# Gated linear attention in a fused decoder kernel: a loop over four batches, rebuilt as one pipeline of 16 units with pair products in four row strips

## The chip, the cores and the metric

The kernel runs on one core of one Trainium2 chip. A core has five engines that this case speaks of: TensorE (PE, with its weight loads as PEld), VectorE (DVE), ScalarE (ACT), GpSimd (POOL) and SyncE (SP), which here only issues transfers. The metric is the device time of one execution in microseconds (us). All data are float32.

## The reference, cut to what matters

The program is two decoder layers of mixed parts, over `x` of 4 batches x 512 tokens x 512 features. The change concerns the first part only, gated linear attention (GLA) with 16 heads, and how the MLP behind it gets its input. Cut to that:

```python
xn = rmsnorm(layernorm(x), ln1_w)              # 4 x 512 x 512
q = xn @ Wq;  k = xn @ Wk * 32 ** -0.5         # 16 heads of 16 channels
gk = log_sigmoid(xn @ Wkg1 @ Wkg2 + bkg2) / 16 # decay, per token and channel
v = xn @ Wv;  g = xn @ Wg + bg                 # 16 heads of 32 channels
def step(S, inp):
    qt, kt, vt, gt = inp
    S = S * jnp.exp(gt)[..., None] + kt[..., None] * vt[..., None, :]
    ot = jnp.einsum('bhk,bhkd->bhd', qt, S)
    return (S, ot)
Sf, o = jax.lax.scan(step, S0, (qh, kh, vh, gh))
o = silu(g) * normalised_per_head(o)
y = layernorm(x) + o @ Wo                      # then a gated MLP, and more parts
```

## The kernel before

The scan is done in blocks of 128 tokens (`TJ` = 4 blocks in a batch). Heads are padded from 16 to 32 channels, so 4 heads fill the 128 partitions: one **unit** is 4 heads of one batch, all 512 tokens, and there are `KD` = 4 units in a batch, 16 in all. Inside a block the attention matrix `A_` (keys on partitions, queries along the free axis, one 128x128 matrix for each head and block) is built in seven levels, `LEVELS` = 1, 2, 4 to 64. At width w the queries in the second half of each run of 2w tokens meet the keys of its first half. A level of a unit is

- **ACT, line 438**: spreads the queries of that level into `qb`, which holds a head's queries on that head's 32 partitions and zeros on the others (four copies of 32 partitions);
- **TensorE, line 370**: `pairs`, four products of 128 keys x 256 columns (4 heads x 64 queries), contracted over all 128 partitions;
- **DVE, line 481**: two predicated copies of 128x512 from PSUM into `A_`;
- **POOL, lines 518, 519 and 525**: the decays of that level are multiplied into the queries and keys, and merged in pairs for the next level.

PSUM has 8 banks. A unit uses four, its products alternate between two pairs of banks, and two units go side by side (`u` = 0, 1). After the seven levels the keys are transposed (line 381), and a chain over the four blocks carries the state and forms the output (lines 392 to 403 on TensorE, 495 to 499 on DVE, 448 on ACT).

Around this stands a loop over the batches, `nc.Fori(0, B)`. Each turn runs, with a barrier of all engines between them: the norms (`layernorm_T`), the projections `v` and `g` (line 302), two pairs of units (each first makes the gate, `q` and `k`, lines 341 and 345), and the head norm with the output projection (lines 539 to 580), which leaves its rows in `o_all` in SBUF. Before the loop all weights are loaded (`load_all`), with `Wq` and `Wk` scattered by the transfer itself into their padded form. After it comes the MLP: its weights and its first norm start at lines 602 and 651.

Of the kernel before, what the change touches and what calls it, by code (L numbers as in the profile page):

```python
# [15 lines left out]
ALU = mybir.AluOpType  # L16
ACT = mybir.ActivationFunctionType
# [176 lines left out]
def gla_layer(nc, C, W):  # L194
# [4 lines left out]

    H, KH, VH, F = 16, 16, 32, 1408
    FM = F // P
    x, ps, ident = C.x, C.ps, C.ident
    with ExitStack() as ctx:
        def sb(name, shape, dt=F32):
            return ctx.enter_context(nc.sbuf_tensor("g_" + name, shape, dt))

        S = Signals(nc, ctx, ["g_ld"])
        Sb = Signals(nc, ctx, LN_SIGNALS + ["r1_rstd", "r1_tr", "r1_xr"])  # L210
        Sf = Signals(nc, ctx, ["f_w0", "f_w1", "f_w2", "f_w2nd", "f_ss", "f_rstd", "f_xr", "f_tr", "f_xT", "f_h", "f_s", "f_g",
                               "f_y", "f_x", "f_o"])
        Sc = Signals(nc, ctx, ["c_gp", "c_p", "c_v", "c_vb"])
        St_ = [Signals(nc, ctx, [f"t{u}_{n}" for n in TILE_SIGNALS], TILE_SIGNALS) for u in range(2)]
        Sn = Signals(nc, ctx, ["n_sq", "n_rs", "n_sg", "n_o", "n_tr", "n_trc", "n_y", "n_g"])
        xa = sb("xa", [P, TJ, D])
        C.xn = xa
        C.xr = sb("xr", [P, TJ, D])
        ln1 = sb("ln1", [P, KD])
        ln2 = sb("ln2", [P, KD])  # L220
        xT = sb("xT", [P, KD, L])
# [4 lines left out]
        o_all = sb("o_all", [P, NT, D])  # L226
        with ctx2:
            wq = sa("wq", [P, KD, D])
# [28 lines left out]
            S.fresh()
            with nc.Block() as blk:
                @blk.vector
                def _(dve):  # L260
                    dve.memset(wq[:, :, :], 0.0)
                    dve.memset(wk[:, :, :], 0.0)
                    dve.memset(wkg2[:, :], 0.0)
                    dve.memset(qb[:, :, :, :, :], 0.0)
                    dve.memset(bkg[:, :], 0.0)
            pairs = [(pad(w[:, :, :])[:, k, :, 0:KH],
                      W[n].rearrange("(k p) (h c) -> p k h c", p=P, c=KH)[:, k])
                     for w, n in ((wq, "L0_attn_Wq"), (wk, "L0_attn_Wk")) for k in range(KD)]
            pairs += [(wkg2[:, :].rearrange("p (h c) -> p h c", c=32)[:, :, 0:KH],
                       W["L0_attn_Wkg2"].rearrange("p (h c) -> p h c", c=KH))]  # L270

            pairs += [(bkg[32 * i:32 * i + KH, :], W["L0_attn_bkg2"][i]) for i in range(4)]
            pairs += [(wkg1[:, :, :], rows(W["L0_attn_Wkg1"])), (wv[:, :, :], rows(W["L0_attn_Wv"])),
                      (wg[:, :, :], rows(W["L0_attn_Wg"])), (wo[:, :, :], rows(W["L0_attn_Wo"])),
                      (bg[:, :], everywhere(W["L0_attn_bg"])), (ln1[:, :], W["L0_attn_ln1_w"]),
                      (ln2[:, :], W["L0_attn_ln2_w"]), 
                      (masku[:, :, :], W["c_masku"]), (bdm[:, :], W["c_heads"])]
            load_all(nc, S, pairs, "g_ld")
            clear_rows(nc, C, 0)
            with nc.Block() as blk:  # L280
                @blk.vector
                def _(dve):
                    dve.tensor_scalar(bkgn[:, :], bkg[:, :], -1.0, None, ALU.mult)

            with nc.Fori(0, B) as b:
# [39 lines left out]
                for t0 in range(0, KD, 2):  # L325
                    for s in St_:
                        s.clear()
# [2832 lines left out]
```

## Time and profile before

| | |
|---|---|
| runs shown | 5860.91, 5862.16, 5872.87 us; median 5862.16 us |
| the profiled execution | 5863.14 us, of which the span of the trace is 5861.1 us |
| busy in the span | PE 5294.3 us (90%), DVE 2819.9 (48%), ACT 2286.6 (39%), POOL 2026.5 (35%) |
| mean granted TensorE clock | 0.943 of full speed |

The busy time of an engine is the time in which it has an instruction under way, and a busy TensorE is not one at its peak. The granted clock is either 1.00 (2.4 GHz) or 0.50 (1.2 GHz) at any moment; a number between is a mean over a stretch. A float32 product of the program appears as two instructions in the records. A duration of one instruction includes its way through the engine, so that instructions in a row start closer together than their durations.

### The profile page before, as it was taken

Reading aid. Unit: us, or ns where it says so; the run is one execution under the profiler, and the core shown is the slowest. Engines: PE = TensorE matmul, PEld = TensorE weight load, DVE = VectorE, ACT = ScalarE, POOL = GpSimd, SP = SyncE. Lnnn points to the kernel's source line nnn. Section 1 sums busy time; section 2 is a strip of 40 time slices with the busy share of each in tenths; the row PEclk is TensorE's granted clock in tenths of the full one; section 3 lists DMA queues with packets and bytes.
Section 4 is the critical chain, followed back from the end, with each engine's and each line's share of the span. In section 5 each row is a group of like instructions: output and inputs, shape, how many; then the busy total and the mean of one; then the engine's idle time right before and its main releaser. Section 6 shows DMA issues by size and latency. Waiting matters only on the chain. (4 is left out here: it accounts for less than half of the span.)

```text
span 5861.1 us, 100056 instructions
## 1 busy us (share of the span) xinstructions
PE 5294.3 (90%) x37850; PEld 3401.9 (58%) x37850; DVE 2819.9 (48%) x5936; ACT 2286.6 (39%) x5192; POOL 2026.5 (35%) x2917
## 2 busy tenths in 40 slices
PE   5696787999898999999999999999996999889998
PEld 2454554444444666666666666666664555567775
DVE  2443543012343666666666666666665666531112
ACT  3443442001213555545554555545552555511110
POOL 1231221000002555655555555655554433220002
PEclk9898898999898999999999999999998999989999
DMA  3000002000100000000000000000001000024553
GB/s 91 1 0 0 0 0 88 0 0 17 44 5 20 17 17 15 13 17 17 17 17 7 17 17 15 13 17 17 17 7 51 5 1 1 21 96 163 172 182 129
DMA packets 152873, 197.06 MB, mean 34 GB/s; under 512 B 36432, under 2 KB 105808, under 8 KB 152400
## 3 DMA queue, kind: packets, MB, share of 16 engines
q1 hardware_dynamic: 122368, 147.95, 8.0%
q10 hardware_dynamic: 24928, 26.19, 1.3%
q0 software_dynamic: 5120, 16.78, 0.9%
q8 instruction: 292, 4.78, 0.3%
q14 instruction: 165, 1.35, 0.1%
HBM read 154.06 MB, written 36.83 MB: 33 GB/s over the span
## 5 line engine op out<-in xcount | busy, mean ns | idle before, releaser
L1920 POOL TENSOR_TENSOR d_KQ<-d_KQ,d_dec 128x256 f32<-128x256 f32 x896 | 603.9, 695 | 613.0 <-PE ps L1449 572.9
L1379 PE MATMUL ps<-d_xT,d_wqkv 128*128 128x512 f32 x1536 | 706.8, 603 | 0.8 <-DVEq L1766 0.8
L1764 DVE SCALAR_TENSOR_TENSOR d_conv<-ps,d_cw,d_conv 128x509 f32<-128x509 f32 (+2 forms) x576 | 431.0, 748 | 57.9 <-issue 24.6
L1379 PEld LDWEIGHTS ps<-d_xT,d_wqkv 128*128 128x128 f32 x1536 | 276.7, 190 | 291.0 <-issue 277.5
L1789 DVE TENSOR_TENSOR d_M<-ps,d_maskf 128x256 f32<-128x256 f32 x448 | 190.7, 426 | 451.8 <-PE ps L1449 447.9
L1449 PE MATMUL ps<-d_KQ,d_kS 128*64 128x64 f32 x6656 | 295.1, 231 | 46.2 <-PEq L54 17.5
L1667 ACT ACTIVATE d_Y<-ps,d_rowm 128x256 f32<-128x256 f32 x256 | 115.7, 476 | 542.1 <-PE ps L1471 542.1
L1449 PEld LDWEIGHTS ps<-d_KQ,d_kS 128*64 128x64 f32 x6656 | 263.4, 143 | 107.0 <-issue 95.7
L2761 PE MATMUL ps<-e_xs,e_w 128*112 128x256 f32 x1472 | 321.5, 379 | 0.0
L1921 POOL TENSOR_TENSOR d_kS<-d_kS,d_dec 128x256 f32<-128x256 f32 x448 | 305.2, 681 | 0.0
L2761 PEld LDWEIGHTS ps<-e_xs,e_w 128*112 128x112 f32 x1472 | 260.5, 177 | 66.7 <-issue 11.3
L370 PE MATMUL ps<-ga_qb,ga_kS 128*128 128x256 f32 x896 | 229.6, 414 | 36.1 <-ACTq L440 35.1
L2841 ACT ACTIVATE e_sl<-ps 112x256 f32<-112x256 f32 x124 | 47.5, 383 | 527.7 <-PE ps L2761 527.7
L508 POOL TENSOR_TENSOR ga_qS<-ga_qS,ga_dec 128x512 f32<-128x512 f32 x16 | 20.3, 1269 | 627.0 <-ACT ga_dec L428 625.1
L1791 DVE COPY_PREDICATED d_A<-d_masku,ps 128x256 f32<-128x256 uint32 x448 | 230.8, 515 | 0.0
L370 PEld LDWEIGHTS ps<-ga_qb,ga_kS 128*128 128x128 f32 x896 | 177.8, 206 | 85.4 <-ACTq L440 60.8
L3051 POOL DMA_INDIRECT e_xn<-rows_out,e_posu x32 | 32.0, 999 | 564.0 <-DMA rows_out<-e_rows 534.4
L1559 PE MATMUL ps<-d_wo,d_kS 128*128 128x512 f32 x512 | 225.1, 592 | 0.4 <-DVE d_kS L1829 0.4
L2958 DVE TENSOR_TENSOR e_hT<-e_sl,ps 112x256 f32<-112x256 f32 x124 | 52.2, 421 | 349.3 <-PE ps L2761 349.3
L2775 PE MATMUL ps<-e_w,e_hT 112*128 112x512 f32 x496 | 217.8, 592 | 0.0
L481 DVE COPY_PREDICATED ga_A<-ga_masku,ps 128x512 f32<-128x512 uint32 x224 | 182.2, 891 | 68.2 <-PE ps L370 66.7
L2013 POOL TENSOR_SCALAR rstda<-mva 128x4 f32<-128x4 f32 x20 | 4.6, 229 | 589.9 <-DVEq L2006 589.9
(438 smaller groups left out, 11409.5 us busy)
## 6 DMA issues: line engine op xcount, KB each, us to landing
e_w<-in_L_ffn_w SPq DMA_DIRECT2D x46, 896.0 KB, 7.9
e_w<-in_L_ffn_w ACTq DMA_DIRECT2D x23, 896.0 KB, 6.8
d_bdec<-scratch SPq DMA_DIRECT2D x32, 512.0 KB, 4.7
e_xr<-rows_in SPq DMA_DIRECT2D x23, 512.0 KB, 3.9
rows_out<-e_rows SPq DMA_DIRECT2D x23, 512.0 KB, 6.3
rows_in<-zero SPq DMA_DIRECT2D x2, 4096.0 KB, 19.9
x<-in_x SPq DMA_DIRECT2D x4, 1024.0 KB, 9.4
g_w<-in_L_attn_W SPq DMA_DIRECT2D x4, 1024.0 KB, 8.3
```

Of the source, the lines that this page charges most:

```text
L370: mm = pe.matmul(ps[:, pair_bank(u, l, c // 2), a:a + 256], kS[:, u, P * c:P * c + P], qb[:, u, c, :, :].rearrange("p i t -> p (i t)"), st ...
L481: dve.copy_predicated(Av[:, :, :, 1, :], masku[:, l, :].unsqueeze(1).broadcast_to((P, 8, 64)).rearrange("p c (n r) -> p c n r", r=w), ps[: ...
L1379: mm = pe.matmul(ps[:, 4 + J % 2, :], wqkv[:, n, k, :], xT[:, k, t:t + L], start=(k == 0), stop=(k == KD - 1))
L1449: mm = pe.matmul(bank[r, :, r.start // 2:r.stop // 2], kS[:, q, cc + r.start:cc + r.stop], t2, start=True, stop=True)
L1559: pe.matmul(ps[:, n % 4, :], kS[:, q, tokens(n)], wo[:, :], start=True, stop=True).then_inc(S["r_y"], 1)
L1764: dve.scalar_tensor_tensor(out[:, 3 - t:L], src[:, 0:L - 3 + t], cw[:, n, bass.ds(head(u), 1), t], out[:, 3 - t:L], ALU.mult, ALU.add)
L1789: dve.tensor_tensor(second(M_[:, cs, :], w), packed(bank[:, :, 0, :], w), packed(maskf[:, l, :].unsqueeze(1).broadcast_to((P, TJ, 64)), w) ...
L1791: dve.copy_predicated(second(A_[:, u % 2, cs, :], w), packed(masku[:, l, :].unsqueeze(1).broadcast_to((P, TJ, 64)), w), packed(bank[:, :, ...
L1920: pool.tensor_tensor(kq2[:, i], kq2[:, i], D1.broadcast_to((P, nblk, w)), ALU.mult)
L1921: pool.tensor_tensor(kf, kf, D2.broadcast_to((P, nblk, w)), ALU.mult)
L2761: mm = pe.matmul(ps[0:FP, 2 * (c % 2) + q, 0:TS], wt[:, k, FP * m:FP * m + FP], rhs, start=(k == 0), stop=(k == KD - 1))
L2775: mm = pe.matmul(ps[:, 4 + j, :], hT[:, n % 2, m, P * j:P * j + P], w2[w][:, m, :], start=(m == 0), stop=(m == FM - 1))
```

## The change

The loop over the batches, its barriers and the side-by-side pair of units are gone. One block runs all 16 units in a row, `NU` = 16, unit n = 4b + t.

- **Pair products**: `kS` and `qS` are used as they are, in four row strips of 32 partitions, one for each head. A level is now 16 products of 32x128 against 32x64, and strip i writes bank i. `qb` and its ACT copies are gone. There is one set of banks for the products, so the products of a level wait for the masking of the level before.
- **Masking**: for the widths 1 to 16 DVE makes four predicated copies of 128x256; for 32 and 64 ACT copies the blocks without a mask (`mask`).
- **Scaling**: the queries are scaled on DVE ahead of its copies, the keys and the decays stay on POOL.
- **Items**: all the other products (T: transposes of the norm, L: gate rank, D: gate, Q, K, V, G: projections, O: transposes of the output, Y: output projection) are items of one order. `items(n, l)` says which come behind the pair products of which level; each takes one of three banks in turn. The gate, `q` and `k` of unit n+1 are made during unit n, the norm and projections of batch b+1 and the output of batch b-1 during batch b.
- **Loads and stores**: the weights are loaded packed and padded by POOL; the first norm no longer waits for them. The rows of each batch go out to DRAM (`C.o_all`), and the MLP stage loads them again.

The core of the diff (the removed lines are those of the functions above; indents halved):

```diff
+  def items(n, l):
+
+    b, t = divmod(n, KD)
+    out = []
+    if n + 1 < NU and l <= 2:
+      out.append((("D", n + 1), ("Q", n + 1), ("K", n + 1))[l])
+    if t == 1 and b >= 1:
+      if l == 0:
+        out += [("O", b - 1, k) for k in range(KD)]
+      elif l <= TJ:
+        out.append(("Y", b - 1, l - 1))
+    if t == 2 and b + 1 < B:
+      out += {3: [("T", b + 1, k) for k in range(KD)], 4: [("L", b + 1)], 5: [("V", b + 1, 0)],
+          6: [("G", b + 1, 0)]}.get(l, [])
+    if t == 3 and b + 1 < B and l < 6:
+      out.append(("VG"[l % 2], b + 1, 1 + l // 2))
+    return out
...
+  HEAD = ([("T", 0, k) for k in range(KD)] + [("L", 0), ("D", 0), ("Q", 0), ("K", 0)]
+      + [(a, 0, j) for j in range(TJ) for a in "VG"])
+  TAIL = [("O", B - 1, k) for k in range(KD)] + [("Y", B - 1, j) for j in range(TJ)]
+  ORDER = HEAD + [i for n in range(NU) for l in range(len(LEVELS)) for i in items(n, l)] + TAIL
+  MADE = {i: n + 1 for n, i in enumerate(ORDER)}
+  BANK = {i: 4 + n % 3 for n, i in enumerate(ORDER)}
+  BEFORE = {i: ORDER[n - 3] if n >= 3 else None for n, i in enumerate(ORDER)}
+  OF_DVE = "DGY"
+  TAKEN = {}
+  for i in ORDER:
+    TAKEN[i] = 1 + sum((o[0] in OF_DVE) == (i[0] in OF_DVE) for o in TAKEN)
+
+  def taken(i):
+    return "w_dve" if i[0] in OF_DVE else "w_act"
...
+          sp.dma_start(rawq, rows(W["L0_attn_Wq"])).then_inc(S["g_qk"], 16)
+          sp.dma_start(rawk, rows(W["L0_attn_Wk"])).then_inc(S["g_qk"], 16)
+          sp.dma_start(rawg, W["L0_attn_Wkg2"]).then_inc(S["g_qk"], 16)
+          sp.dma_start(wkg1[:, :, :], rows(W["L0_attn_Wkg1"])).then_inc(S["g_s"], 16)
+          sp.dma_start(ln1[:, :], W["L0_attn_ln1_w"]).then_inc(S["g_s"], 16)
+          sp.dma_start(ln2[:, :], W["L0_attn_ln2_w"]).then_inc(S["g_s"], 16)
...
+          sp.dma_start(wo[:, :, :], rows(W["L0_attn_Wo"])).then_inc(S["g_o"], 16)
+          clear_part(sp, C, 0)
+          for b in range(B):
+            sp.wait_ge(S["w_dve"], TAKEN[("Y", b, TJ - 1)])
+            sp.dma_start(dram[b], xa[:, b % 2, :, :]).then_inc(S[f"g_st{b % 2}"], 16)
+          for i in range(2):
+            sp.wait_ge(S[f"g_st{i}"], 16 * B // 2)
...
+          def pairs(n, l, w):
+            p = n % 2
+            if l == 0:
+              pe.wait_ge(S["q0"], n + 1)
+              if n >= 1:
+                pe.wait_ge(S["o_sb"], TJ * n)
+                pe.wait_ge(S["state"], (TJ - 1) * n)
+            else:
+              pe.wait_ge(S["q_scaled"], 7 * n + l)
+              pe.wait_ge(S["k_scaled"], 7 * n + l)
+              if l <= 5:
+                pe.wait_ge(S["masked"], 5 * n + l)
+              else:
+                pe.wait_ge(S["masked_act"], 2 * n + l - 5)
+            for c in range(TJ):
+              for i in range(4):
+                r = slice(32 * i, 32 * i + 32)
+                mm = pe.matmul(ps[:, i, 64 * c:64 * c + 64], kS[r, p, P * c:P * c + P],
+                       halves(qS[r, p, P * c:P * c + P], w)[1], start=True, stop=True)
+            mm.then_inc(S["pairs"], 1)
...
+          def states(n):
+            p = n % 2
+            b, t = divmod(n, KD)
+            hs = slice(P * t, P * t + P)
+            pe.wait_ge(S["k_scaled"], 7 * n + 7)
+            pe.wait_ge(S["q_scaled"], 7 * n + 7)
+            pe.wait_ge(S["masked_act"], 2 * n + 2)
+            for c in range(TJ):
+              mm = pe.transpose(ps[:, 0, P * c:P * c + P], kS[:, p, P * c:P * c + P], ident[:, :])
+            mm.then_inc(S["kt"], 1)
...
+          for i in HEAD[:8]:
+            item(i)
+          for i in HEAD[8:]:
+            item(i)
+          diagonal(0)
+          for n in range(NU):
+            for l, w in enumerate(LEVELS):
+              pairs(n, l, w)
+              for i in items(n, l):
+                item(i)
+              if l == 4 and n + 1 < NU:
+                diagonal(n + 1)
+            states(n)
+          for i in TAIL:
...
+          def mask(n, l, w):
+            act.wait_ge(S["pairs"], 7 * n + l + 1)
+            for k in range(0, P, 2 * w):
+              keys = slice(k, k + w)
+              op = act.copy(A_[keys, n % 2, :, k + w:k + 2 * w].rearrange("p (i c) s -> p i c s", c=TJ),
+                     ps[keys, 0:4, 0:4 * 64].rearrange("p i (c s) -> p i c s", s=64)[
+                       :, :, :, k // 2:k // 2 + w])
+            op.then_inc(S["masked_act"], 1)
...
+          gate_silu(0)
+          for n in range(NU):
+            b, t = divmod(n, KD)
+            m = n + 1
+            for l, w in enumerate(LEVELS):
+              if l >= 5:
+                mask(n, l, w)
+              for i in items(n, l):
+                if i[0] == "D":
+                  gate_abs(m)
+                elif i[0] not in OF_DVE:
+                  take(i)
+              if m < NU and l == 1:
+                gate_ln(m)
+              if m < NU and l == 2:
+                gate_exp(m)
+              if t == 0 and b >= 1 and l == 2:
+                head_squares(b - 1)
+              if t == 0 and b >= 1 and l == 4:
+                head_rstd(b - 1)
+              if t == 2 and b + 1 < B and l == 1:
...
+          def level(n, l, w):
+            p = n % 2
+            src = dec if l % 2 == 0 else dec2
+            nblk = L // (2 * w)
+            pr = src[:, p, 0:2 * nblk].rearrange("p (n a) -> p n a", a=2)
+            q2 = halves(qS[:, p, :], w)[1]
+            dve.wait_ge(S["pairs"], 7 * n + l + 1)
+            dve.tensor_tensor(q2, q2, pr[:, :, 0:1].broadcast_to((P, nblk, w)), ALU.mult
+                     ).then_inc(S["q_scaled"], 1)
+            if l >= 5:
+              return
+            for h in range(2):
+              Av = A_[:, p, 8 * h:8 * h + 8, :].rearrange("p (i c) (n a r) -> p i c n a r", c=TJ, a=2, r=w)
+              for i in range(2):
+                op = dve.copy_predicated(
+                  Av[:, i, :, :, 1, :],
+                  masku[:, l, :].unsqueeze(1).broadcast_to((P, TJ, 64)).rearrange(
+                    "p c (n r) -> p c n r", r=w),
+                  ps[:, 2 * h + i, 0:256].rearrange("p (c n r) -> p c n r", c=TJ, r=w))
+            op.then_inc(S["masked"], 1)
+            dve.drain()
...
+              level(n, l, w)
+              for i in items(n, l):
+                if i[0] in OF_DVE:
+                  take(i)
+              if m < NU and l == 1:
+                gate_sum(m)
+              if m < NU and l == 5:
+                diagonal(m)
+              if t == 0 and b >= 1:
+                if l == 0:
+                  head_mean(b - 1)
+                if l == 1:
+                  head_centre(b - 1)
+                if l == 3:
+                  head_square_sum(b - 1)
+                if l == 6:
+                  head_scale(b - 1)
+              if t == 1 and b + 1 < B and l == 5:
+                ln_stats(dve, C, S, b + 1)
+              if t == 2 and b + 1 < B and l == 0:
+                norm(b + 1)
+              if t == 2 and b + 1 < B and l == 2:
+                scaled(b + 1)
+            states(n)
+          head_mean(B - 1)
+          head_centre(B - 1)
+          head_square_sum(B - 1)
+          head_scale(B - 1)
...
+            p = n % 2
+            src, dst = (dec, dec2) if l % 2 == 0 else (dec2, dec)
+            nblk = L // (2 * w)
+            pr = src[:, p, 0:2 * nblk].rearrange("p (n a) -> p n a", a=2)
+            k1 = halves(kS[:, p, :], w)[0]
+            pool.wait_ge(S["pairs"], 7 * n + l + 1)
+            pool.tensor_tensor(k1, k1, pr[:, :, 1:2].broadcast_to((P, nblk, w)), ALU.mult)
+            pool.tensor_tensor(dst[:, p, 0:nblk], pr[:, :, 0], pr[:, :, 1], ALU.mult)
...
+          pool.memset(bkg[:, :], 0.0)
+          pool.drain().then_inc(S["g_zero"], 1)
+          pool.memset(wkg2[:, :], 0.0)
+          pool.memset(wq[:, :, :], 0.0)
+          pool.memset(wk[:, :, :], 0.0)
+          ln_rstd(pool, C, S, 0)
+          pool.wait_ge(S["g_qk"], 48)
+          pool.drain()
+          pool.tensor_copy(padded(wkg2[:, :]), packed(rawg))
+          for k in range(KD):
+            pool.tensor_copy(padded(wq[:, k, :]), packed(rawq[:, k, :]))
+            pool.tensor_copy(padded(wk[:, k, :]), packed(rawk[:, k, :]))
+          pool.wait_ge(S["g_s"], 16 * 10)
+          pool.tensor_scalar(bkgn[:, :], bkg[:, :], -1.0, None, ALU.mult)
+          pool.drain().then_inc(S["g_pad"], 1)
+          rms(0)
+          products(0)
...
+              level(n, l, w)
+              if m < NU and l == 3:
+                products(m)
+              if m < NU and l == 5:
+                queries(m)
+              if t == 1 and b + 1 < B and l == 6:
+                ln_rstd(pool, C, S, b + 1)
+              if t == 2 and b + 1 < B and l == 1:
+                rms(b + 1)
+            if t == 0 and b >= 1:
+              gated(b - 1)
+          gated(B - 1)
+
...
+        for b in range(B):
+          sp.dma_start(o_all[:, TJ * b:TJ * b + TJ, :], C.o_all.rearrange("(b j p) d -> b p j d", p=P, j=TJ)[b]
+                ).then_inc(Sf[f"f_oa{b}"], 16)
+          if b >= 1:
+            continue
+          load_group(sp, 0)
+        for g in (1, 2):
...
```

## Rows read from the trace of the kernel before

**Rows 1.** Windows by stage: busy us of each engine (instructions), granted clock, DMA share, GB/s.

```profile
16.30:49.30 33.00, 0.00 (x0) 0.00 (x0) 5.96 (x6) 0.14 (x1) 0.00 (x0) 1.00 0.83 157
...
124.50:906.90 782.40, 616.76 (x2436) 404.40 (x2436) 351.60 (x471) 348.04 (x739) 199.92 (x350) 0.87 0.00 0
906.90:943.90 37.00, 17.68 (x48) 9.27 (x48) 16.68 (x11) 5.51 (x8) 0.00 (x0) 0.72 0.00 0
```

**Rows 2.** Timeline of one level, late in a unit pair: start, us, engine, line, operation.

```profile
881.48 1.64 ACT L438 COPY ga_qb<-ga_qS 32x256 f32<-32x256 f32 x4 [0.52 <-PE ps L370]
...
883.15 1.31 DVE L481 COPY_PREDICATED ga_A<-ga_masku,ps 128x512 f32<-128x512 uint32 x2 [0.41 <-PE ps L370]
...
883.27 1.65 ACT L438 COPY ga_qb<-ga_qS 32x256 f32<-32x256 f32 x4 [0.15 <-PE ps L370]
```

**Rows 3.** Timeline of TensorE: products in row strips, square tiles and the whole array.

```profile
4632.99 1.13 PE L2208 MATMUL ps<-a_kT,a_qT 32*128 32x512 f32 x4
4632.99 0.30 PEld L2208 LDWEIGHTS ps<-a_kT,a_qT 32*128 32x128 f32 x4 [0.17 <-issue]
...
1958.27 1.15 PE L1471 MATMUL ps<-d_T,d_M 64*64 64x64 f32 x32
...
79.64 3.60 PE L302 MATMUL ps<-ga_wv,g_xT 128*128 128x512 f32 x8
...
72.66 0.30 PEld L302 LDWEIGHTS ps<-ga_wv,g_xT 128*128 128x128 f32 x2 [0.85 <-issue]
...
164.09 0.98 PE L403 MATMUL ps<-ga_v,ga_A 128*128 128x32 f32 x8
```

**Rows 4.** By line: predicated copies of 128x256, and of 128x512 at widths 1, 2.

```profile
L1791 DVE COPY_PREDICATED d_A<-d_masku,ps x6: 424/432/716, 1954.5 to 1969.2; 128x256 f32<-128x256 uint32 x6
...
L481 DVE COPY_PREDICATED ga_A<-ga_masku,ps x3: 1318/1345/1364, 128.4 to 130.7; 128x512 f32<-128x512 uint32 x3
```

**Rows 5.** Groups by line and shape, first 1000 us: busy us, mean ns | idle before.

```profile
L525 POOL TENSOR_TENSOR ga_kS<-ga_kS,ga_dec 128x256 f32<-128x256 f32 x112 | 76.1, 680 | 42.0 <-PE ps L370 30.6 <-issue 11.3
...
L470 DVE TENSOR_TENSOR ga_A<-ps,ident 128x2048 f32<-128x2048 f32 x16 | 35.8, 2282 | 0.0
...
L462 DVE TENSOR_TENSOR ga_dec<-ga_dec 128x512 f32<-128x512 f32 x16 | 10.3, 688 | 11.4 <-ACT ga_dec L418 11.4
...
L312 ACT COPY ga_v<-ps 128x512 f32<-128x512 f32 x16 | 9.4, 585 | 87.6 <-PE ps L302 87.6
...
L418 ACT ACT_TABLE_LOAD x8 | 10.3, 1283 | 0.5
```

**Rows 6.** Timeline of the state chain of a pair of units, and the last output copy.

```profile
155.81 0.63 PE L381 MATMUL ps<-ident,ga_kS 128*128 128x128 f32 x4 [1.08 <-DVE ga_A L481]
...
157.31 0.47 PE L392 MATMUL ps<-ga_v,ga_kt 128*128 128x128 f32 x2
...
166.22 0.27 ACT L448 COPY ga_o<-ps 128x128 f32<-128x128 f32 x1 [0.85 <-PE ps L403]
```

**Rows 7.** Timeline: first norm's statistics, the last batch's end, the MLP's start.

```profile
49.31 2.47 DVE L78 BATCH_NORM_STATS2 st<-x 128x6 f32 x4 [0.86 <-PEq L54]
...
923.91 3.67 PE L575 MATMUL ps<-ident,ga_o 128*128 128x128 f32 x16 [17.42 <-DVEq L553]
...
928.26 14.00 PE L580 MATMUL ps<-ga_wo,g_xT 128*128 128x512 f32 x32 [0.67 <-ACT g_xT L568]
...
943.95 0.63 ACT L651 ACTIVATE g_xr<-g_o_all 128x512 f32<-128x512 f32 x1 [15.74 <-PEq L54]
...
948.01 4.48 POOL L706 TENSOR_TENSOR x<-x,g_o_all 128x2048 f32<-128x2048 f32 x1
```

**Rows 8.** DMA issues, first 60 us: KB each, median us to landing.

```profile
ga_wg<-in_L_attn_Wg ACTq DMA_DIRECT2D x1, 1024.0 KB, 5.4
```

**Rows 9.** Windows of 2 us around the end of a state chain, columns as in the first group.

```profile
166.00:168.00 2.00, 0.99 (x3) 0.57 (x3) 0.00 (x0) 0.27 (x1) 0.00 (x0) 0.72 0.00 0
...
170.00:172.00 2.00, 2.00 (x4) 0.78 (x3) 1.18 (x2) 0.63 (x1) 0.00 (x0) 0.50 0.01 4
```

More of the change, by code:

```diff
@@ L269, in gla_layer @@
[L269 to L277, printed above, removed]
@@ new lines, in states @@
+                    def states(n):
+                        Dc = dec2 if len(LEVELS) % 2 else dec
+                        p = n % 2
+                        for c in range(TJ - 1):
+                            dve.wait_ge(S["dstate"], (TJ - 1) * n + c + 1)
+                            if c == 0:
+                                dve.tensor_tensor(state[:, 0, :], ps[:, 1, 0:P], bdm[:, :], ALU.mult)
+                            else:
+                                dve.tensor_tensor(tmp[:, :], ps[:, 1, 0:P], bdm[:, :], ALU.mult)
+                                dve.drain()
+                                dve.scalar_tensor_tensor(state[:, c, :], state[:, c - 1, :], Dc[:, p, c:c + 1],
+                                                         tmp[:, :], ALU.mult, ALU.add)
+                            dve.drain().then_inc(S["state"], 1)
@@ new lines, in _ @@
+                    norm(0)
+                    scaled(0)
+                    dve.wait_ge(S["g_s"], 16 * 10)
+                    take(("D", 0))
+                    gate_sum(0)
+                    for i in HEAD[8:]:
+                        if i[0] == "G":
+                            take(i)
+                    diagonal(0)
+                    dve.drain()
+                    for n in range(NU):
+                        b, t = divmod(n, KD)
+                        m = n + 1
+                        for l, w in enumerate(LEVELS):
+                            level(n, l, w)
+                            for i in items(n, l):
+                                if i[0] in OF_DVE:
+                                    take(i)
+                            if m < NU and l == 1:
[17 more added lines that the diff above has]
+                                scaled(b + 1)
+                        states(n)
@@ L593, in xT_of, with load_group @@
         def xT_of(b):
-            return xT if b % 2 == 0 else xa
+            return xT[:, b % 2]
+        def load_group(sp, n):
+            own = slice(P * GROUPS[n][0], P * GROUPS[n][1])
+            sp.dma_start(w1[:, :, own], rows(W["L0_attn_W1"])[:, :, own]).then_inc(Sf[f"f_w{n}"], 16)
+            sp.dma_start(w3[:, :, own], rows(W["L0_attn_W3"])[:, :, own]).then_inc(Sf[f"f_w{n}"], 16)
         Sf.fresh()
```

609 lines of the change are left out of this document (295 added, 314 removed).

## Prediction

> **What bounds the kernel now.** I read the windows by stage first [rows 1]: the loads take until 49.3 us, the first batch's norm, projections and gates run to 124.5, then come the levels and chains of all batches with the barriers between them, 782.4 us, then the last output, 37.0 us. The MLP starts at 943.9 [rows 7]. Only what lies ahead of that, 16% of the span, is touched. TensorE shows 617 of the 782 us as busy, so it is not simply full: the granted clock there is 0.87, and its busy time is partly products at 1.2 GHz and partly a level's products running side by side with waits. The timeline of a late level shows who sets the pace [rows 2]: the ACT spread takes 1.64 us and starts anew every 1.8 us (881.48, then 883.27), while DVE's copies take 1.31 of the same 1.8. TensorE needs 4 products of 256 columns, as much as half an item of 512 columns (8 instructions in 3.60 us, 3.45 where others follow [rows 3]), 1.72 us. So a level of a unit costs about 1.85 us, three engines nearly in balance, because two units hide each other's round trips. Beside the levels stand the chains and everything that the barriers expose: 37 us at a batch's end, and some 55 at its start.
>
> **The price of a pair level after.** A level now has 32 instructions (16 products), 8 to a strip. The trace has strips of 32 rows in another part [rows 3]: four instructions of 512 columns in two strips take 1.13 us, where one after the other they would take half of 3.45, 1.72, and four weight loads span 0.30 us, as two do for the whole array. So two strips do run, and load, side by side. Whether four do is not shown. Within a strip an instruction with few columns goes by its weight load: 0.98/8 = 0.122 us for 128 columns. Four strips at once give 8 x 0.122 + 0.2 for the way through = 1.2 us; two at a time 1.95; one after the other 32 x 0.122 = 3.9. The 64x64 tiles, 32 in 1.15 us, are the nearest row for such a mix. I take 1.2, bounds 1.15 and 3.9.
> The Trainium skill, TensorEngine Tiling (Array Packing), section Key Properties, says that a change of the tiling mode drains TensorE, which speaks against 112 levels of two changes each; no row isolates it. At an estimated 0.1 us a change the sum would come out 22 us longer.
>
> **The round trip.** There is one unit in flight and one set of product banks, so the level is a ring: products, DVE's query scaling and four copies, next products. The copies of 128x256 take 0.43 us and at their slow form 0.72 [rows 4]; the slow form is that of widths 1 and 2, where the 128x512 copy takes 1.35 against 0.66 later [rows 2, 4]. Overlapped they step by 0.34 and 0.57, so four make 1.35 and 2.3. The query scaling, from 128x512 in 0.69 [rows 5], is 0.37 for half, and I take 0.5 at widths 1 and 2 for the stride (POOL's same product has mean 0.68, the upper bound). With 0.2 for both hand-offs: widths 1, 2: 1.2+0.5+2.3+0.2 = 4.2 us; widths 4 to 16: 1.2+0.37+1.35+0.2 = 3.1. POOL's key scaling (0.68) and merge lie beside that. At widths 32 and 64 ACT's two copies of 512 columns (0.59 each) and POOL's steps (about 1.2) set the ring; at the last one DVE first makes the next unit's diagonal (2.28 [rows 5]); both together 5.2 us. The state chain of a unit, from the rows of two units (155.8 to 166.5 [rows 6]) less what their interleaving adds: transposes and key copy 1.5, four blocks 4.9, output copy 0.5, that is 6.9.
> A unit: 2x4.2 + 3x3.1 + 5.2 + 6.9 = 29.8. Plus a stall that comes with every unit: at width 2 item Q (3.45) is queued ahead of ACT's copy of it, its table load (1.28) and the logarithm, and DVE's `gate_sum` waits for that in order, with the next level's copies behind it. It is 7.0 us after the products where 4.85 would do, and item K (3.45) follows at width 4: +3.0. So **32.8 us for a unit, 525 for 16**.
>
> **What the items add where DVE does not cover them.** An item of 512 columns is 3.45 us on TensorE; a level leaves 1.7 to 3.0 free.
> - t = 0 (3 batches): four DVE passes of 2.28 over the heads and ACT's squares: +4.2 each.
> - t = 1: O and Y. At width 1 the fourth O waits for banks behind ACT's gate work, +2.4; Q+Y and K+Y (6.9 each) +6.25; two more Y and the diagonal +4.2: 12.9, in 3 batches. The norm's statistics on DVE (2.47 [rows 7], with what follows 3.1) at width 32, in 3 batches.
> - t = 2 (3 batches): T +2.2, L and diagonal +2.6, V and G at widths 32 and 64 +4.2: 9.
> - t = 3 (3 batches): V and G at six levels, +1.4+6.25+1.6+2.6+3.3, and the silu ahead of the key copy on ACT +1.8: 17.
> Sum 3x(4.2+12.9+3.1+9+17) = 139, less 3 for the last unit: the loop is 525+139-3 = **661 us at full clock**.
> **The clock.** After a chain of narrow products the clock went to 0.50 and stayed there for some 7 us [rows 9]. I count one such stretch for each unit, and two where few items run; TensorE's share of the ring doubles there (1.2, and part of an item): 3.5 us a unit, **+56**, bounds +25 and +110. Loop: 717.
>
> **Head.** The first norm starts at 16.3 instead of 49.3. POOL's three memsets of up to 128x2048 have no row; DVE's pass over this shape bounds them by 2.28, POOL's product at 4.48 [rows 5, 7], I take 3 each for the large two. Then POOL pads q and k in 8 copies (0.68 each, as its 128x256 product), and only then does `rms(0)`: 16.5+6.5 for memsets, +1.5 for the first rstd, +5.5, +1.5 is 31.5, and with DVE's scaling T starts at 34, L, D, Q, K by 51, eight V and G of 3.45 by 79, the diagonal by 81. First pair products at **81, before 124.5: -43.5**.
> **Loop**: 717 against 782.4: **-65**.
> **Tail**: the same chain, 37.0 before, with the gating on POOL (4.48 instead of 2.28): 39. The store of the last batch, 1 MB, must land before the block ends; a load of this size lands in 5.4 us [rows 8], for the write I take 8, after DVE's last addition: 47, **+10**.
> **MLP start**: its first squares began at once [rows 7]; now they wait for the reload of 1 MB: 5.4 or more, **+7**. Behind it each weight group comes later too, under cover of the norm. The rest is untouched.
>
> Sum -43.5-65+10+7 = **-91.5 us**. The profiled execution took 5863.1, so 5771.6; it stands 1 us above the median 5862.2, from which I get 5770.7. Predicted: **5771 us**.
>
> **Rivals.**
> - *The levels pair up better than I lay them out* (the stalls behind Q and the uneven items are half as long, since bank and queue waits overlap): 661 becomes about 585, the end 5695. For it: TensorE's own work in the loop is only some 540 us (112x1.2, 16 chains, 16 times D, Q, K, three batches of the rest). Against: queues are in order, and the waits that I name are in the code. Chance 0.22.
> - *The clock stays low.* The loop has more gaps of 1 to 2 us than the one before: +54 more, 5825. Chance 0.12.
> - *Only two strips at a time*: 0.75 us x 112 = +84, 5855, no change. The rows show two and no more. Chance 0.10.
> - *The strips go one after the other* (the slower side): +2.7 x 112 = +302, 6073. Its place is the pair products, its price 2.7 us a level; slower begins when a level's products exceed 1.2 + 91.5/112 = 2.0 us. Against it stand the two strips at once. Chance 0.06.
> The Trainium skill, same page, section PSUM Bottleneck, warns that after tiling the evacuation of PSUM can become the bound. The trace agrees so far: DVE's 1.7 to 2.8 us of a ring exceed 1.2.
> - My forecast, 5735 to 5815 on its own: 0.50.
>
> **How the numbers follow.** What a measurement can tell from no change is 0.2%, 12 us. The forecast, the better pairing and the low clock are all faster, 0.84, and of the two-strip case about 0.03: faster 0.87; same 0.04; slower 0.03 + 0.06 = 0.09. The range 5690 to 5850 leaves out the serial strips (0.06), half of the two-strip case and some of the better pairing: under 0.2.
>
> **What would show it.** Right: the first pair products near 81 us, the MLP's first squares near 852, 32 strip instructions in about 1.2 us, DVE's copies following them at once, TensorE's waits at the next level ending with DVE, a unit every 33 us at t = 0 and near 45 to 50 at t = 1 and 3. Wrong: strip instructions stepping by 0.06 us or more; products waiting for POOL; the granted clock of the loop under 0.75 or over 0.95; a first norm that waits for POOL's memsets past 30 us; the MLP start no later than one norm chain after the store.

## The result and the profile after

The changed kernel takes 5822.23 us (median, 5821.09 to 5823.88), the kernel before 5861.53 (5859.65 to 5872.87): a ratio of 0.9929, 95% interval 0.9912 to 0.9946. It is faster by 39 us, where 91 were forecast. The time lies inside the range, and on the spot where the rival "The clock stays low" had put it (5825). In what follows "after" is the changed kernel.

The windows of after by stage (us; busy us and instructions of TensorE, its weight loads, DVE, ACT, POOL; granted clock, DMA share, GB/s):

```profile
0.00:74.60 74.60, 43.62 (x118) 20.48 (x118) 11.80 (x29) 17.12 (x27) 13.51 (x24) 1.00 0.52 178
...
74.60:848.90 774.30, 647.70 (x5151) 447.60 (x5150) 344.35 (x660) 219.92 (x358) 195.09 (x269) 0.74 0.01 5
848.90:899.90 51.00, 19.87 (x48) 10.13 (x48) 12.11 (x9) 7.75 (x13) 4.49 (x1) 0.67 0.15 51
899.90:5820.20 4920.30, 4610.89 (x35226) 2971.45 (x35226) 2429.72 (x5412) 1904.66 (x4396) 1823.51 (x2561) 0.95 0.12 38
```

Against [rows 1]: the head ends at 74.6 instead of 124.5, -49.9; the loop of levels and chains takes 774.3 instead of 782.4, -8.1; the tail 51.0 instead of 37.0, +14.0; the unchanged rest, from the MLP's first squares on, 4920.3 instead of 4917.2, +3.1. The sum is -40.9, from a span of 5861.1 to 5820.2. So nearly the whole gain is the head, and the pipeline itself gave back almost all that it saved. The granted clock of the loop stands at 0.74, where it was 0.87. With levels of 1.0 and 0.5 alone, the time at the low one is 2 x (1 - 0.74) x 774 = 402 us now and 203 us before.

One unit in the timeline of after, from the copies of its width-2 level on:

```profile
82.36 2.43 DVE L626 COPY_PREDICATED ga_A<-ga_masku,ps 128x256 f32<-128x256 uint32 x4
...
86.81 1.12 PE L399 MATMUL ps<-ga_qS,ga_kS 32*128 32x64 f32 x32
86.92 0.59 ACT L466 COPY ga_qS<-ps 128x512 f32<-128x512 f32 x1 [7.55 <-PE ps L354]
87.57 1.28 ACT L482 ACT_TABLE_LOAD   x1
...
89.53 0.69 DVE L601 TENSOR_TENSOR ga_dec<-ga_dec 128x512 f32<-128x512 f32 x1 [4.75 <-ACT ga_dec L482]
...
92.03 1.12 PE L399 MATMUL ps<-ga_qS,ga_kS 32*128 32x64 f32 x32 [0.47 <-DVE ga_A L626]
93.21 0.43 DVE L619 TENSOR_TENSOR ga_qS<-ga_qS,ga_dec 128x256 f32<-128x256 f32 x1 [1.32 <-PE ps L399]
93.55 1.42 DVE L626 COPY_PREDICATED ga_A<-ga_masku,ps 128x256 f32<-128x256 uint32 x4
95.11 1.98 PE L399 MATMUL ps<-ga_qS,ga_kS 32*128 32x64 f32 x32 [1.96 <-DVE ga_A L626]
...
99.06 1.98 PE L399 MATMUL ps<-ga_qS,ga_kS 32*128 32x64 f32 x32 [0.16 <-DVE ga_A L626]
...
105.61 1.12 PE L411 MATMUL ps<-ident,ga_kS 128*128 128x128 f32 x4 [1.23 <-POOLq L761]
...
108.06 1.75 PE L431 MATMUL ps<-ga_v,ga_A 128*128 128x32 f32 x8
...
117.47 1.99 PE L399 MATMUL ps<-ga_qS,ga_kS 32*128 32x64 f32 x32 [0.40 <-issue]
```

The ring is there as drawn. At full clock 32 strip instructions take 1.12 us and the ring steps by 3.08 (92.03 to 95.11). Then the same instructions take 1.98, the ring steps by 3.95 (95.11 to 99.06), and the state chain, from 105.61 to the next unit's first products at 117.47, takes 11.9 us instead of 6.9. The windows of after around it show the clock switching between its two levels:

```profile
84.70:94.80 10.10, 7.98 (x78) 4.07 (x76) 4.03 (x12) 5.01 (x6) 2.22 (x5) 1.00 0.01 3
94.80:117.40 22.60, 18.43 (x152) 17.43 (x152) 6.55 (x14) 3.81 (x8) 5.38 (x8) 0.50 0.00 1
117.40:128.90 11.50, 10.21 (x72) 6.00 (x73) 6.73 (x12) 1.32 (x2) 2.99 (x4) 0.50 0.01 1
128.90:139.10 10.20, 7.77 (x96) 4.36 (x98) 4.12 (x11) 5.01 (x6) 3.12 (x5) 1.00 0.00 0
139.10:161.90 22.80, 17.32 (x140) 16.33 (x137) 9.14 (x21) 3.81 (x8) 5.82 (x10) 0.50 0.00 1
```

It fell at 94.8, when TensorE had run one level's strips since the last item (at 92.03) and then waited for DVE; it came back at 128.9, after an 11.5 us stretch of two levels' strips, a gate and the start of an item Q, with 10.2 us busy, and fell again 10 us later. That is 34 us of a cycle of 44 at half speed. It is not one short stretch behind each chain, as I had read from [rows 9]: here it is most of a unit, and the chain itself lies in it. The units differ: the t = 0 ones of the later batches are low for 38 us each, the t = 1 ones for 20 to 23, and those with many items (t = 2 and 3, the last two units aside) for 12 to 16.

### The profile page after: what moved, and what is told of

The parts are those of the page before. It is cut to its first block and busy times, and to the rows that moved or that the text cites. A ratio compares the mean times of both kernels' runs of the same rounds, so it can differ in the third digit from the quotient of the medians.

```text
span 5820.2 us, 104324 instructions
## 1 busy us (share of the span) xinstructions
PE 5322.1 (91%) x40538; PEld 3449.7 (59%) x40538; DVE 2798.0 (48%) x6110; ACT 2149.4 (37%) x4793; POOL 2036.6 (35%) x2855
## 5 line engine op out<-in xcount | busy, mean ns | idle before, releaser
L860 PE MATMUL ps<-g_xT,g_w 128*128 128x512 f32 x704 | 303.4, 592 | 0.8 <-ACT g_xT L889 0.8
L759 POOL TENSOR_TENSOR ga_kS<-ga_kS,ga_dec 128x256 f32<-128x256 f32 x112 | 96.5, 861 | 549.8 <-PE ps L399 549.3
L399 PE MATMUL ps<-ga_qS,ga_kS 32*128 32x64 f32 x3584 | 166.4, 336 | 77.6 <-DVE ga_A L626 48.5
L860 PEld LDWEIGHTS ps<-g_xT,g_w 128*128 128x128 f32 x704 | 133.4, 190 | 167.6 <-issue 166.5
L399 PEld LDWEIGHTS ps<-ga_qS,ga_kS 32*128 32x128 f32 x3584 | 150.4, 244 | 132.1 <-issue 116.8
```

The costliest lines, as they stand in the source:

```text
L399: mm = pe.matmul(ps[:, i, 64 * c:64 * c + 64], kS[r, p, P * c:P * c + P], halves(qS[r, p, P * c:P * c + P], w)[1], start=True, stop=True)
L860: mm = pe.matmul(ps[:, 2 * (M % 2) + n, :], w[:, k, P * m:P * m + P], xT_of(b)[:, k, :], start=(k == 0), stop=(k == KD - 1))
```

## The experiments

Two theories were put against each other. A: the granted clock costs what is missing, because the ring and the chain hold little besides strip and narrow products and waits. B: it is the order of the queues (the stall behind item Q, uneven items), and the clock is a by-product. All ratios are to the kernel before. Loop windows are taken like the 774.3 above, from the first pair products to the end of the last unit; low time is worked out from the clock as above, from unrounded values.

| kernel | us (median) | ratio, 95% | loop us | clock | low us |
|---|---|---|---|---|---|
| after | 5822.2 | 0.9929 (0.9912-0.9946) | 774.3 | 0.74 | 402 |
| fill_levels | 5762.8 | 0.9827 (0.9810-0.9843) | 705.7 | 0.89 | 154 |
| fill_chain | 5797.5 | 0.9888 (0.9866-0.9909) | 746.6 | 0.79 | 307 |
| fill_both | 5737.1 | 0.9789 (0.9770-0.9808) | 692.5 | 0.92 | 116 |
| fill_narrow | 5877.6 | 1.0024 (1.0014-1.0035) | 833.4 | 0.72 | 466 |
| pairs_twice | 5949.3 | 1.0145 (1.0126-1.0164) | 915.6 | 0.72 | 517 |
| gate_first | 5802.2 | 0.9888 (0.9864-0.9912) | 759.4 | 0.74 | 388 |
| fill_gate | 5733.0 | 0.9767 (0.9750-0.9783) | 686.0 | 0.93 | 102 |
| fill_best | 5740.8 | 0.9789 (0.9772-0.9806) | 689.5 | 0.93 | 102 |
| before_fill | 5874.9 | 1.0016 (1.0006-1.0026) | 782.1 | 0.97 | 41 |

The unchanged rest of the program differs by up to 20 us between these profiles (4907 to 4927), so where two totals lie closer than that, I go by the loop windows. Each of them comes from one profile; by how much a loop varies by itself was not measured, so differences of a few us between two loops are not shown.

**fill_levels, fill_chain, fill_both: extra products in TensorE's gaps.** Nothing reads their results; the reference's computation is all there. One of them (two instructions, 256 columns over the whole array) takes 0.43 us. `spare` gives each level as many as its gap holds by my sum; the chain gets two behind the transposes and one behind each block's output.

```
def fill(k, made):
    if k: pe.wait_ge(S["diag_sb"], made)
    for _ in range(k):
        pe.matmul(ps[:, 7, 256:512], ident[:, :], wv[:, 0, 0:256], start=True, stop=True)
...
         for i in items(n, l): item(i)
+        if l <= 4: fill(spare(n, l), n + 1)
+        if l == 6: fill(spare(n, l), min(n + 2, NU))
...
+def spare(n, l):                       # us that are free, by 0.43 a filler
+    left = (2.8, 2.8, 1.7, 1.7, 1.7, 1.2, 2.4)[l]
+    for i in items(n, l): left -= {"D": 0.86, "T": 0.86, "O": 0.86}.get(i[0], 3.45)
+    if l == 4 and n + 1 < NU: left -= 1.0
+    return max(0, int(left / 0.43 + 0.3))
```

The chain's edit in `states` (with the two behind the transposes): fill_chain has it alone, fill_levels the levels' alone, fill_both has both.

```
         mm.then_inc(S["o"], 1)
+        fill(0 if c < TJ - 1 else 1, min(n + 2, NU))
```

> The kernel after, with filler products added on TensorE (128x128 against 128x256 into an unread part of bank 7) behind the pair products, as many as fit the time that the ring of a level leaves free by my sum; nothing in the state chain. Theory A (the loop is 58 us longer than forecast because TensorE's granted clock is 0.50 for half of it, after stretches of few and narrow products): the clock of the loop rises from 0.74 to 0.82 or more, a light level steps by 3.1 us instead of 3.9, and the time falls by 20 to 60 us, to 5760 to 5800. Theory B (queue order and DVE's copies set the loop whatever the clock): no gain, or 5 to 20 us longer, since TensorE has more to do.

> As before, and two filler products while ACT copies the transposed keys, one behind the last block of each state chain. Theory A: the clock of the loop is above 0.90, the chain from the first transposes to the next pair products takes some 7 us instead of 12, the time falls by 70 to 110 us, to 5710 to 5750. Theory B: no gain or slower.

> Fillers of 256 columns only in the state chain (two under ACT's key copy, one at its end), none in the levels. If the chain is what drops the clock, most of the gain of fillers in both places is here: 5740 to 5760. If the light levels ahead of it drop it, the clock is already low when the chain starts and the fillers only lengthen it: 5800 to 5840.

The windows of the three loops, fill_levels first:

```profile
76.50:782.20 705.70, 640.08 (x5461) 429.90 (x5460) 343.40 (x660) 219.82 (x358) 197.46 (x269) 0.89 0.02 6
```

```profile
74.60:767.10 692.50, 641.47 (x5557) 431.58 (x5556) 346.38 (x660) 219.12 (x358) 201.02 (x269) 0.92 0.02 6
```

```profile
76.50:823.10 746.60, 634.62 (x5246) 431.21 (x5246) 344.44 (x661) 219.49 (x358) 195.20 (x269) 0.79 0.02 5
```

TensorE runs 406 more instructions in fill_both and is busy for 641 us instead of 648: the additions are paid by the products around them, now at 2.4 GHz. The loop is 81.8 us shorter and the program 85.1 (5822.2 to 5737.1). The levels' fillers alone give 59 us, as forecast for them; the chain's alone give 25, between the two cases that had been laid out for them. The queues' order is untouched, so B cannot explain this, and A holds. The unit of above, in the timeline of fill_both:

```profile
90.47 1.12 PE L399 MATMUL ps<-ga_qS,ga_kS 32*128 32x64 f32 x32 [0.47 <-DVE ga_A L646]
91.52 1.99 PE L442 MATMUL ps<-ga_wv,ident 128*128 128x256 f32 x8
93.56 1.12 PE L399 MATMUL ps<-ga_qS,ga_kS 32*128 32x64 f32 x32
...
96.64 1.12 PE L399 MATMUL ps<-ga_qS,ga_kS 32*128 32x64 f32 x32 [0.54 <-DVE ga_A L646]
99.12 1.99 PE L399 MATMUL ps<-ga_qS,ga_kS 32*128 32x64 f32 x32 [1.36 <-ACT ga_A L513]
101.03 4.15 PE L442 MATMUL ps<-ga_wv,ident 128*128 128x256 f32 x10
105.02 0.60 PE L411 MATMUL ps<-ident,ga_kS 128*128 128x128 f32 x4
106.62 0.98 PE L432 MATMUL ps<-ga_v,ga_A 128*128 128x32 f32 x8
...
111.89 1.12 PE L399 MATMUL ps<-ga_qS,ga_kS 32*128 32x64 f32 x32
```

Four fillers lie between the first two levels, and the ring still steps by 3.09 and 3.08: DVE sets it. The chain, 105.02 to 111.89, takes 6.9 us, the number of the prediction. Over all 16 units the chains take 113 us, where they took 178 in after, so 64 of the loop's 82 us are won there. Not every filler is free: five of them lie in the last level, and it lasts 5.9 us (99.12 to 105.02) where it lasted 3.2 in after (102.40 to 105.61, at half clock). Over the 16 units this level takes 20 us longer than in after, so `spare` gave it too many.

**fill_narrow: the same gaps, other products.** As fill_both, but 1.75 products of 32 columns stand for each of 256:

```
-for _ in range(k): pe.matmul(ps[:, 7, 256:512], ident, wv[:, 0, 0:256], ...)
+for _ in range(int(1.75 * k + 0.5)): pe.matmul(ps[:, 7, 256:288], ident, wv[:, 0, 0:32], ...)
```

**pairs_twice: doubled strips.** The pair products of each level are computed twice over, into the same banks.

```
-for c in range(TJ):
+for c in list(range(TJ)) * 2:
```

> The same places as the kernel with fillers in levels and chain, and the same time in them at full clock, but of products with 32 moving columns (1.75 of them for each one of 256 columns, 0.245 us each by the rows of the state chain). If the clock falls because TensorE has gaps, any work that fills them keeps it: clock of the loop above 0.9, 5725 to 5750. If what matters is how many columns go through, it stays near that of the kernel after: 0.74 to 0.82 in the loop, 5800 or more.

> The kernel after with every row-strip product issued twice in a row (32 instead of 16 for each level). It adds 0.9 us a level at full clock and 1.8 at half, all of it in the ring. If strip products count as work for the clock, the loop's clock rises above 0.85 and the time is 5822 + 112 x 0.9 less some 80 won back, 5830 to 5860. If they count as little, the clock stays under 0.78 and the time is 5950 to 6020.

The two loops, fill_narrow first:

```profile
76.50:909.90 833.40, 792.98 (x5896) 593.37 (x5896) 342.07 (x662) 219.65 (x358) 196.27 (x269) 0.72 0.01 5
```

```profile
74.60:990.20 915.60, 801.31 (x8735) 594.05 (x8734) 340.59 (x660) 219.82 (x358) 198.76 (x269) 0.72 0.01 5
```

In fill_narrow TensorE counts as busy for 793 of 833 us, 95%, a larger share than in fill_both (93%), and the clock is 0.72. Part of that share comes of the low clock itself, at which every product lasts longer; but where the clock is full, 14 of the narrow instructions take 1.75 us (at 96.39) in the place of 8 wide ones in 1.99, and it falls all the same. Filling the gaps alone is thus not what kept the clock in fill_both. What was put in them is: with 256-column products over the whole array the clock stayed, with 32-column products and with doubled strips it did not. The timeline of pairs_twice shows the doubled strips at either level of the clock:

```profile
80.30 3.69 PE L399 MATMUL ps<-ga_qS,ga_kS 32*128 32x64 f32 x64 [2.61 <-DVE ga_A L626]
...
89.25 2.01 PE L399 MATMUL ps<-ga_qS,ga_kS 32*128 32x64 f32 x64
```

64 instructions take 2.01 us and 32 take 1.12, so 8 more instructions in each strip cost 0.89 us at full clock, 0.111 each, where 0.122 was taken from [rows 3]. The loop grew by 141.3 us over 112 levels, 1.26 a level, between the 0.89 and the 1.70 (3.69 - 1.99) that the two clock levels give; doubling the strips did not raise the clock, and the time is just under what was expected for that case.

**gate_first, fill_gate: the stall behind Q.** ACT does the gate's logarithm ahead of its copy of item Q.

```
+if m < NU and l == 1: gate_ln(m)
 for i in items(n, l):
     ...
-if m < NU and l == 1: gate_ln(m)
```

> The kernel after with one order changed: at width 2 ACT makes the logarithm of the gate ahead of its copy of q, so that it no longer waits for item Q. If the stall of DVE's gate_sum costs what I put into the sum (2.15 us of each unit), 15 units give 25 to 32 us less, 5790 to 5797. If item K behind it or the clock takes its place, the gain is under 10 us.

> Fillers in levels and chain, and the logarithm ahead of the copy of q. If both are separate terms the gains add up: 5680 to 5720. If the stall behind Q is hidden by TensorE's own items once the clock is full, it is no better than the fillers alone by more than 10 us.

The timeline of gate_first, same unit as above:

```profile
79.63 1.28 ACT L482 ACT_TABLE_LOAD   x1
...
85.14 0.69 DVE L601 TENSOR_TENSOR ga_dec<-ga_dec 128x512 f32<-128x512 f32 x1
...
86.87 1.12 PE L399 MATMUL ps<-ga_qS,ga_kS 32*128 32x64 f32 x32
87.92 3.70 PE L354 MATMUL ps<-ga_xT,ga_wk 128*128 128x512 f32 x8
88.06 0.43 DVE L619 TENSOR_TENSOR ga_qS<-ga_qS,ga_dec 128x256 f32<-128x256 f32 x1 [2.23 <-PE ps L399]
...
91.55 1.12 PE L399 MATMUL ps<-ga_qS,ga_kS 32*128 32x64 f32 x32
```

The table load comes 8 us earlier, `gate_sum` lies ahead of the products, and DVE takes up their result at once: the step to the next level is 4.68 us (86.87 to 91.55), where it was 5.22 (86.81 to 92.03). The stall is real, but the loop gains 15 us (774.3 to 759.4), where I expected 25 to 32, or under 10. On top of the fillers it is 6.5 in the loops (692.5 to 686.0) and 4 in the medians, which is not clear of how single runs of either spread (5729 to 5755, 5722 to 5739): the second case, no more than 10 us beyond the fillers. Item K follows at once (87.92, and the next strips right behind it), so most of what the logarithm gives up TensorE's queue takes back. The clock stays at 0.74. B explains a fifth of what A does.

**fill_best: two more of the kind.** The silu goes behind the key copies on ACT, and blocks 1 to 3 of the t = 0 chains get a filler each.

```
+states(n)
 if t == 3 and b + 1 < B: gate_silu(b + 1)
-states(n)
...
-fill(0 if c < TJ - 1 else 1, ...)
+fill((1 if t == 0 and b >= 1 and c else 0) if c < TJ - 1 else 1, ...)
```

> Fillers in both places, one more in each block of the chain where t = 0, the gate's logarithm ahead of the copy of q, and the silu of the next batch behind the chain on ACT instead of ahead of its key copy. The silu is worth 1.8 us in 3 units by my sum, the clock at t = 0 some 10 us in all: 5705 to 5730.

A miss: 689.5 us for the loop against 686.0, with the same clock, 0.93. The two edits together gained nothing that can be seen; the run does not part them.

**before_fill: the clock of the kernel before.** Fillers of the same kind in its barriers and chains: 24 ahead of each norm's first product, 8 behind the diagonals, one behind blocks 0 and 3 of each chain, 38 ahead of the output projection.

```
+for _ in range(24): pe.matmul(ps[:, 7, 256:512], C.ident, C.wv[:, 0, 0:256], ...)
 pe.wait_ge(S[tag + "_xr"], TJ)
...
+fill(pe, 8, 2)
 for l, w in enumerate(LEVELS):
```

> The kernel before, with the same filler products of 256 columns where its TensorE waits: 24 ahead of the transposes of the norm, 8 behind the diagonal of a pair of units, two in each unit's state chain, 38 ahead of the transposes of the output. It has half as much time at the low clock to win back (203 us of 782, and much of that while TensorE has nothing to do): transposes at full speed twice a batch, three pair levels and the first products of the second pair, some 12 to 16 us a batch, so 5800 to 5815. If that holds, the pipeline with fillers (5737) is still 60 to 80 us ahead at a like clock, and the change had that in it. If the kernel before falls to 5760 or less, the gain of the pipeline at a like clock is small.

```profile
128.80:910.90 782.10, 697.75 (x2985) 483.60 (x2984) 351.05 (x470) 346.67 (x739) 200.11 (x350) 0.97 0.00 1
```

A miss too: the clock rose from 0.87 to 0.97, the low time fell from 203 to 41 us, and the loop stayed where it was (782.4 to 782.1). That could mean that the clock costs nothing in that kernel, or that the fillers cost what the clock gave. The windows of one batch part the two: its start up to the first pair products, the seven levels of a pair of units, its chain, and the way to the next pair. First the kernel before, then before_fill:

```profile
270.30:349.80 79.50, 55.25 (x142) 24.89 (x141) 19.49 (x32) 30.37 (x50) 2.54 (x3) 0.84 0.00 0
349.80:379.40 29.60, 28.40 (x113) 22.26 (x114) 21.34 (x26) 21.17 (x52) 22.12 (x41) 0.92 0.00 0
379.40:391.70 12.30, 10.95 (x97) 10.63 (x95) 4.48 (x12) 3.26 (x10) 0.61 (x1) 1.00 0.00 0
391.70:417.70 26.00, 21.31 (x52) 9.58 (x52) 9.43 (x10) 11.27 (x19) 2.54 (x2) 0.84 0.00 0
```

```profile
269.00:354.10 85.10, 67.97 (x206) 37.12 (x205) 19.50 (x32) 30.06 (x50) 2.57 (x3) 0.92 0.00 1
354.10:382.00 27.90, 26.11 (x114) 20.54 (x114) 21.35 (x26) 21.16 (x52) 22.15 (x41) 1.00 0.00 1
382.00:395.60 13.60, 12.52 (x105) 11.97 (x103) 4.49 (x12) 3.29 (x10) 0.62 (x1) 1.00 0.00 1
395.60:418.70 23.10, 21.77 (x70) 11.50 (x69) 9.43 (x10) 11.31 (x20) 2.61 (x3) 1.00 0.00 1
```

The fillers cost what the clock gave. Where the fillers add nothing to the path, the higher clock shortens the work: the levels by 1.4 to 2.3 us each time, the way to the second pair by 2.8 to 3.1, the output's transposes by 1.6. Elsewhere the fillers lengthen it: each chain by 1.3 us, each batch's start by 5.6 to 8.1, where the 24 ahead of its norm last 13.4 us and the transposes follow them without a wait. Over the loop some 31 us are won, for 162 us less at the low level, and as much is lost. So the clock did cost the kernel before at least 0.19 us for each low us. The pipeline's loop is 8 us shorter with the clock as granted, and 782.1 - 692.5 = 90 us shorter with fillers in both; an estimate without the 31 us that they cost in before_fill, and with their cost in fill_both left in, is some 60.

## Why the prediction was half right

By its own steps, forecast first:

- *First pair products at 81*: 74.6. The bound taken for POOL's two large memsets, 3 us each, was too high, and so were 0.68 us for each padding copy (0.39 to 0.59). DVE's scaling of the norm starts at 27.6 instead of 31.5, and the transposes at 29.4 instead of 34:

```profile
16.22 1.80 POOL L772 MEMSET ga_wq<- 128x2048 f32 x1
...
27.58 1.67 DVE L656 TENSOR_SCALAR g_xr<-ga_xa,rstd 128x512 f32<-128x512 f32 x4 [4.12 <-POOL rstd L737]
```

  That is 6.4 us better than forecast.
- *Four strips at once, 1.2 us*: 1.12. The rivals of two strips at a time and of one after the other fall. A drain at each change of the tiling mode is what the Trainium skill (TensorEngine Tiling (Array Packing), section Key Properties) states. The ring cannot show its cost: between the strips at 92.03 and 95.11 no other product runs, and DVE sets the step. It can show where TensorE sets the pace: in gate_first the next strips come 3.63 us behind the start of item K (87.92 to 91.55), where an item that others of its kind follow takes 3.43 (46.21 to 49.64 in after), and K comes 1.05 us behind the start of its strips (86.87 to 87.92), where eight instructions by 0.111 take 0.89. That is 0.16 to 0.20 us a change of the tiling mode (an estimate from these rows). Whether it is a drain or the way through the engine no run parts; my 1.2 us for a level of strips had 0.2 for that way in it, and the level of 4.68 us is 1.2 + 3.45 almost to the point.
- *The ring 3.1, width 1 4.2, chain 6.9*: 3.08, 4.14 (111.89 to 116.03 in fill_both) and 6.9 at full clock. The levels with Q and K together take 9.9 in the lightest unit (forecast 4.2 + 3.1 + 3.0), widths 32 and 64 together 4.9 in the 14th unit of after, which has no item there and a clock near full (forecast 5.2). DVE ends most of the waits of the pair products, 48.5 of 77.6 us, as this group of after over the first 940 us shows:

```profile
L399 PE MATMUL ps<-ga_qS,ga_kS 32*128 32x64 f32 x3584 | 166.4, 336 | 77.6 <-DVE ga_A L626 48.5 <-ACT ga_A L493 13.7 <-POOLq L761 9.2
```

- *Units*: in fill_both a light unit, one with little but its own items, takes 34.5 to 37.3 us (forecast 32.8; the last one 31.7), t = 0 41.6 (37.0), t = 1 50.7 (48.8), t = 2 41.6 (41.8), t = 3 50.5 (49.8). The light and the t = 0 units are up to 4.6 us over the forecast; in the light ones up to 2.9 of it is the last level with its fillers. *The levels pair up better* falls: no kernel came near its loop of 585, the shortest is 686 (fill_gate).
- ***The clock. +56, bounds +25 and +110*: this is the step that failed.** The mechanism was named; its size was wrong, and by more than a factor of two. From after to fill_both the low time drops by 286 us and the loop by 81.8, 0.29 us for each us at the low level. By that (an estimate) the 402 low us of after cost 115 us, and the loop at full clock would be 774 - 115 = 659, where the prediction's own sum had 661. The fillers' own price is in this: without the 20 us of the last levels it would be 0.36 us, 143 in all, and a loop of 631. Either lies above the stated bound of 110. The step had two things wrong. It counted one stretch of 7 us for each unit, two where few items run, so at most 224 us in 16 units, where 402 came. And it put the stretch behind the chain, with the chain itself at full clock: in after 13 of the 16 chains take 11.8 us or more and all of them 178 us, where 16 x 6.9 = 110, with the three silus 116, were in the sum. That is 62 of the 113 us by which the loop exceeds the forecast at full clock. Behind the chain of [rows 9] the clock had come back soon, but there TensorE went straight into the gates, q and k of the next pair (2.00 of 2 us busy from 170 on); at the ends of its batches the kernel before had low stretches of 17 to 24 us too. In the ring of after it came back only with a run of items: 34 us of 44. The loop came out at 774.3 instead of 717, +57, which alone exceeds the whole miss of 51. The sign that I had named for it, a clock of the loop under 0.75, is there.
- *Tail +17* (the chain of the output 2, store 8, reload 7): +14. The output itself takes 40 us to DVE's last addition (forecast 39). After's last addition, the store, the reload and the MLP's first squares:

```profile
888.14 0.69 DVE L595 TENSOR_TENSOR ga_xa<-ga_xa,ps 128x512 f32<-128x512 f32 x1 [2.74 <-PE ps L370]
888.86 0.36 SPq L318 DMA_DIRECT2D o_all<-ga_xa  x1
893.79 0.36 SPq L828 DMA_DIRECT2D g_o_all<-o_all  x1
899.85 0.63 ACT L883 ACTIVATE g_xr<-g_o_all 128x512 f32<-128x512 f32 x1 [28.11 <-DMA g_o_all<-o_all]
```

  The store holds the reload back by 4.9 us instead of 8, and the reload costs 6.1.
- *The rest is untouched*: +3.1, within what it varies by.

The sum, measured less forecast: head -6.4, loop +57.3, tail -3, rest +3.1, together +51; that is the miss. That the time falls within 3 us of the rival's 5825 is in part luck: the head was 6 us shorter than forecast and the tail 3. The low clock was a rival with a chance of 0.12 and a price of +54 on top of the +56, and it came true with +57. The trace had spoken for it: low already for 203 of 782 us, with the pair products still over the whole array. I should have counted what the ring gives TensorE between two runs of items, and did not.

Two figures ahead of the result do not fit their rows, and neither is in the sum: a level of a unit in the kernel before is 29.6/14 = 2.1 us over the seven levels of a pair (349.8 to 379.4), not 1.85; and "a unit every 33 us at t = 0" is that of a light unit, since the sum itself has 37 there.

The Trainium skill (TensorE: Matmul & The Clock Gate, section A second HAM failure mode: psum-queue depth-cycling) describes a kernel whose short idles between groups of products made the clock swing between its levels. This trace agrees that it swings, but with the idles filled by 32-column products TensorE was busy 95% of the time and the clock still stood at 0.72: here the idles alone were not what kept it low.

Open: why the unchanged rest varies by 20 us between profiles, what about the products keeps the clock (their columns, or that they span the whole array), and how much of the remaining 102 to 116 low us, and of the 20 us that the fillers of the last level cost, could be had. The best version measured is fill_gate, 5733.0 us, 2.3% under the kernel before and 1.5% under after.

## What to carry to other kernels

When a change makes TensorE's work shorter, in strips or with few columns, recount where its clock will be: the time at the low level is a term of the sum of its own, to be read from the trace as 2 x (1 - clock) x window and priced only where TensorE is on the path (0.29 us for each low us here, at least 0.19 in the kernel before). Count the narrow chain itself to the low stretch, not only what comes behind it. Wide products whose results nobody reads, placed in waits that another engine sets, took 85 us off, more than the 51 by which the forecast had been missed. Where they outlast the wait they cost time, and can take back all that the clock gives, as in before_fill; so measure them stage by stage. Before blaming a stall that the timeline shows, ask what is queued behind it: removing this one gave 15 us of some 30.

## What the runs showed of the hardware

- Four strips of 32 rows run at once: 32 instructions (32 rows, 64 columns) take 1.12 us at full clock, 64 take 2.01; at half clock 1.98 and 3.69.
- Where TensorE sets the pace, each change between strips and whole-array products costs 0.16 to 0.20 us (an estimate: in gate_first 1.05 us against 0.89, and 3.63 against 3.43).
- With the same gaps filled, the clock of the loop was 0.92 with 256-column products and 0.72 with 32-column ones, at a busy share of 93% and 95%.
- POOL's memset of 128x2048 floats took 1.80 us, against 4.48 for its product of this size [rows 7].
- DVE's four predicated copies of 128x256 took 1.42 us at widths 4 and up and 2.43 at width 2, for the same number of elements.
